# A gated cross-attention kernel: bias added into PSUM before the second half of the sum, and the last row tile weighted in pieces

**Trace summary.** One profiled execution on the slowest core, in us unless ns is written; L12 is line 12 of the kernel. 1 busy time (PEld: TensorE's weight loads), 2 busy tenths in 40 slices (PEclk: granted clock), 3 DMA queues, 4 the chain that ended last, 5 costly groups with the idle time before them and its releaser, 6 DMA issues.

```text
span 158.3 us, 1802 instructions; the slowest of 8 cores (155.5 to 158.3 us)
## 1 busy us (share of the span) xinstructions
PE 142.9 (90%) x744; PEld 122.7 (77%) x744; DVE 77.3 (49%) x95; ACT 57.8 (37%) x83; POOL 4.9 (3%) x19
## 2 busy tenths in 40 slices
PE   0099999999999999999999999999999999999900
PEld 0078888888998998888888888988898888888900
DVE  0196445988329743727197910001350833653661
ACT  3156454589138605124649700001130221313221
POOL 1000000000000000000000000000001001001110
PEclk9999999999999999999999999999999999999985
DMA  4999999999991000300005900000000110300303
GB/s 83 227 300 301 358 319 333 341 258 318 344 348 56 0 0 2 118 19 0 2 0 146 384 4 0 0 0 0 0 4 0 72 60 0 132 0 4 132 0 132
DMA packets 4616, 18.99 MB, mean 120 GB/s; under 512 B 512, under 2 KB 512, under 8 KB 3584
## 3 DMA queue, kind: packets, MB, share of 16 engines
q1 hardware_dynamic: 4320, 18.35, 34.6%
q10 hardware_dynamic: 288, 0.52, 1.9%
HBM read 16.78 MB, written 2.10 MB: 119 GB/s over the span
## 4 chain that ended last, share of the span: by engine, by line
PE 82%; DVE 7%; DMA 4%; ACT 3%; issue 1%; POOLq 0%; POOL 0%; ACTq 0%
PE psum L486 78%; DMA wt_raw<-in_wt 4%; PE psum L548 3%; DVE g_l L320 3%; ACT g_h L205 1%; DVE gate L432 1%; ACT gate L300 1%; DVE gate L438 1%; DVE row L445 1%; PE psum L578 1%; ACT gate L295 1%; DVE row L450 0%; ACT row L312 0%; DVE memt_l L320 0%; DVE row L466 0%
## 5 line engine op out<-in xcount | busy, mean ns | idle before, releaser
L486 PE MATMUL psum<-g_h,a_h 128*128 128x512 f32 (+1 forms) x72 | 26.7, 371 | 0.1
L486 PE MATMUL psum<-g_h,a_l 128*128 128x512 f32 (+1 forms) x72 | 26.4, 366 | 0.0
L486 PE MATMUL psum<-g_l,a_h 128*128 128x512 f32 (+1 forms) x72 | 26.3, 366 | 0.0
L486 PE MATMUL psum<-g_l,memt_h 128*128 128x512 f32 (+1 forms) x72 | 26.3, 366 | 0.0
L486 PE MATMUL psum<-g_h,memt_h 128*128 128x512 f32 (+1 forms) x72 | 26.3, 366 | 0.0
L486 PE MATMUL psum<-g_h,memt_l 128*128 128x512 f32 (+1 forms) x72 | 26.3, 365 | 0.0
L432 DVE TENSOR_TENSOR gate<-psum,bias 128x512 f32<-128x512 f32 (+1 forms) x9 | 5.7, 631 | 35.9 <-PE psum L486 35.9
L320 DVE TENSOR_TENSOR g_l<-g_raw,g_h 128x2048 fp32r<-128x2048 f32 x8 | 18.1, 2287 | 6.1 <-ACT g_h L205 6.1
L486 PE MATMUL psum<-wt_h,ct_h 128*128 128x512 f32 x32 | 13.1, 453 | 7.7 <-DVE wt_h L325 7.7
L295 ACT ACTIVATE gate<-gate 128x512 f32<-128x512 f32 (+1 forms) x9 | 5.3, 584 | 40.2 <-DVE gate L432 40.2
L205 ACT ACTIVATE g_h<-g_raw 128x2048 fp32r<-128x2048 f32 x8 | 15.2, 1925 | 4.5 <-DMA g_raw<-in_g 3.7
(11 more groups left out here) (65 smaller groups left out, 189.8 us busy)
## 6 DMA issues: line engine op xcount, KB each, us to landing
g_raw<-in_g SPq DMA_DIRECT2D x8, 1024.0 KB, 15.5
a_raw<-in_xt SPq DMA_DIRECT2D x4, 512.0 KB, 15.8
row<-in_x SPq DMA_DIRECT2D x4, 512.0 KB, 6.4
wt_raw<-in_wt SPq DMA_DIRECT2D x3, 512.0 KB, 9.8
out<-row SPq DMA_DIRECT2D x3, 512.0 KB, 2.6
ct_raw<-in_ct SPq DMA_DIRECT2D x4, 256.0 KB, 7.3
bias<-in_b_gate SPq DMA_DIRECT2D x1, 512.0 KB, 28.4
norm<-in_norm_w SPq DMA_DIRECT2D x1, 512.0 KB, 3.7
```

What stands on the lines that cost most here:

```text
L486: return nc.tensor.matmul(tile, a, m, start=start, stop=stop, skip_group_check=True)
```

**Old kernel.**

| quantity | value |
|---|---|
| time, median of 3 runs | 161.25 us |
| time of the profiled execution | 160.08 us |
| its span, slowest core (4) | 158.3 us |
| spans of the 8 cores | 155.5 to 158.3 us |
| busy: PE / DVE / ACT / POOL | 90% / 49% / 37% / 3% |
| chain that ended last, PE's share | 82% |
| granted TensorE clock, 0 to 151 us | 1.00 |
| last store: issue to landing (ScalarE's, SyncE's) | 2.8, 2.5 us |

**Task.**

```python
memory_proj = einsum('bme,de->bmd', memory, W_mem)
scores = einsum('bnd,bmd->bnm', hidden_states, memory_proj) / sqrt(D)
attn = softmax(scores, axis=-1)
memory_context = einsum('bnm,bmd->bnd', attn, memory_proj)
gate_input = concatenate([hidden_states, memory_context], axis=-1)
gate = sigmoid(einsum('bnf,df->bnd', gate_input, W_gate) + b_gate)
fused = hidden_states + gate * memory_context
out = fused * rsqrt(mean(square(fused), axis=-1) + 1e-6) * norm_w
```

**Change tried.** The bias is added in place in PSUM between the two parts of a unit's sum: VectorE adds it as soon as the x part is there (units 0, 2, 4, 6, 1, 3, 5, 7 in one go, unit 8 after unit 0's `add_x`), and TensorE waits for it before the memory part. The sigmoid reads PSUM itself and waits for the memory part. In the last row tile all of the weight is multiplied in by VectorE in three pieces (512, 256, 256 columns) before the root is known; the multiplication by the root is then split at column 384 (ScalarE 384 columns, VectorE 640) in place of 512. Row tile 2 is scaled in two halves around unit 6.

```diff
             def sigmoid(u):
-                g = gates[u][:, :]
-                act.wait_ge(pre_done, u + 1)
-                nc.scalar.activation(g, g, ACT.Sigmoid).then_inc(sig_done, 1)
+                _, start, stop, bk = UNITS[u]
+                act.wait_ge(gate_mm, gate_done(f"G{u}"))
+                nc.scalar.activation(gates[u][:, :], psum[:, bk, 0:stop - start], ACT.Sigmoid).then_inc(sig_done, 1)
...
-            for u in range(LAST - 1):
+            for u in range(LAST):
                 sigmoid(u)
                 square(u)
-            sigmoid(LAST - 1)
             sigmoid(LAST)
-            square(LAST - 1)
...
-            nc.scalar.activation(row[:, n, HALF[0]], row[:, n, HALF[0]], ACT.Copy, scale=rstd[:, n:n + 1]
+            nc.scalar.activation(row[:, n, :SPLIT], row[:, n, :SPLIT], ACT.Copy, scale=rstd[:, n:n + 1]
...
-            def pre(u):
+            def add_bias(u):
+
                 _, start, stop, bk = UNITS[u]
-                dve.wait_ge(gate_mm, gate_done(f"G{u}"))
-                if u == 0:
-                    dve.wait_ge(bias_in, DMA)
-                nc.vector.tensor_tensor(gates[u][:, :], psum[:, bk, 0:stop - start], bias[:, start:stop], ALU.add
-                                        ).then_inc(pre_done, 1)
+                dve.wait_ge(gate_mm, gate_done(f"F{u}"))
+                nc.vector.tensor_tensor(psum[:, bk, 0:stop - start], psum[:, bk, 0:stop - start], bias[:, start:stop],
+                                        ALU.add).then_inc(bias_added, 1)
...
-            def scale(n, first):
+            def scale(n, cols):
                 dve.wait_ge(rstd_done, n + 1)
-                nc.vector.scalar_tensor_tensor(row[:, n, first:], row[:, n, first:], rstd[:, n:n + 1], norm[:, first:],
+                nc.vector.scalar_tensor_tensor(row[:, n, cols], row[:, n, cols], rstd[:, n:n + 1], norm[:, cols],
                                                ALU.mult, ALU.mult).then_inc(scaled, 1)
 
-            for u in range(LAST - 1):
-                pre(u)
-                if u in (2, 4):
-                    scale(u // 2 - 1, 0)
-                elif u == 6:
-                    scale(2, 0)
+            def weigh(n, cols):
+                nc.vector.tensor_tensor(row[:, n, cols], row[:, n, cols], norm[:, cols], ALU.mult
+                                        ).then_inc(weighted, 1)
+
+            dve.wait_ge(bias_in, DMA)
+            for u in BIAS_ORDER[:-1]:
+                add_bias(u)
+            dve.wait_ge(norm_in, DMA)
+            n = NT - 1
+            for u in range(LAST - 2):
                 gate_mem(u)
                 add_x(u)
                 if u == 0:
-                    dve.wait_ge(norm_in, DMA)
-
-            n = NT - 1
-            dve.wait_ge(sq_done, 7)
-            nc.vector.tensor_tensor(row[:, n, HALF[0]], row[:, n, HALF[0]], norm[:, HALF[0]], ALU.mult
-                                    ).then_inc(weighted, 1)
-            pre(LAST - 1)
+                    add_bias(LAST)
+                if u in (2, 4):
+                    scale(u // 2 - 1, slice(0, D))
+            scale(2, HALF[0])
+            gate_mem(LAST - 2)
+            add_x(LAST - 2)
+            scale(2, HALF[1])
             gate_mem(LAST - 1)
             add_x(LAST - 1)
-            pre(LAST)
+
+            dve.wait_ge(sq_done, LAST - 1)
+            weigh(n, HALF[0])
+            dve.wait_ge(sq_done, LAST)
+            weigh(n, slice(512, 768))
             gate_mem(LAST)
             add_x(LAST)
...
-            scale(n, BANK)
+            weigh(n, slice(768, D))
+            dve.wait_ge(weighted, 3)
+            dve.wait_ge(rstd_done, NT)
+            nc.vector.tensor_scalar(row[:, n, SPLIT:], row[:, n, SPLIT:], rstd[:, n:n + 1], None, ALU.mult
+                                    ).then_inc(scaled, 1)
...
                 pe.wait_ge(memt_low, 4 * b + 4)
                 pe.wait_ge(g2_low, 2 * h + 2)
+                pe.wait_ge(bias_added, biased(u))
...
-            pe.wait_ge(pre_done, 1)
+            pe.wait_ge(sig_done, 1)
             over_x(8)
```

More of the change, by code:

```diff
@@ L89, in build, with biased @@
                       "G7", "G8"]
+        BIAS_ORDER = [0, 2, 4, 6, 1, 3, 5, 7, 8]
+        SPLIT = 384
+        def biased(u):
+            return BIAS_ORDER.index(u) + 1
         def gate_done(name):
@@ L124, in build @@
         memt_mm, memt_high, memt_low = sem("memt_mm"), sem("memt_high"), sem("memt_low")
-        gate_mm, pre_done, sig_done, gm_done = sem("gate_mm"), sem("pre_done"), sem("sig_done"), sem("gm_done")
+        gate_mm, bias_added, sig_done, gm_done = sem("gate_mm"), sem("bias_added"), sem("sig_done"), sem("gm_done")
         added, sq_done, guarded_done, rstd_done = sem("added"), sem("sq_done"), sem("guarded_done"), sem("rstd_done")
@@ L167, in _ @@
             for n in range(NT - 1):
-                sp.wait_ge(scaled, n + 1)
+                sp.wait_ge(scaled, n + 1 if n < 2 else 4)
                 sp.dma_start(out[:, n, :], row[:, n, :]).then_inc(out_done, DMA)
-            sp.wait_ge(scaled, NT)
-            sp.dma_start(out[:, NT - 1, HALF[1]], row[:, NT - 1, HALF[1]]).then_inc(out_done, DMA)
+            sp.wait_ge(scaled, NT + 1)
+            sp.dma_start(out[:, NT - 1, SPLIT:], row[:, NT - 1, SPLIT:]).then_inc(out_done, DMA)
             sp.wait_ge(out_done, (NT + 1) * DMA)
@@ L311, in _ @@
             act.wait_ge(rstd_done, NT)
-            nc.scalar.activation(row[:, n, HALF[0]], row[:, n, HALF[0]], ACT.Copy, scale=rstd[:, n:n + 1]
+            nc.scalar.activation(row[:, n, :SPLIT], row[:, n, :SPLIT], ACT.Copy, scale=rstd[:, n:n + 1]
                                  ).then_inc(first_scaled, 1)
             act.wait_ge(first_scaled, 1)
-            act.dma_start(out[:, n, HALF[0]], row[:, n, HALF[0]]).then_inc(out_done, DMA)
+            act.dma_start(out[:, n, :SPLIT], row[:, n, :SPLIT]).then_inc(out_done, DMA)
         @block.vector
```

**Predicted.** TensorE was taken to bound the kernel, leaving only its 7.6 us tail to gain from. Terms -1.03 + 0.3 - 0.13 gave about -0.9 us, so 160.4 us, range 159.3 to 161.3.

**Outcome.** Run time went down by 0.65%.

| | before | after |
|---|---|---|
| time, median | 160.34 us | 159.14 us |
| ratio after / before | | 0.9935, 95% interval 0.9911 to 0.9959 |
| span of the profiled execution, slowest core | 158.3 us (core 4) | 157.5 us (core 2) |
| last matmul's end to the span's end, median of the 8 cores | 7.48 us | 6.48 us |

The kernel became faster by 0.65%, about 1.0 us of 160.34; the medians themselves lie 1.20 us apart. They are over 11 runs each; before the change three runs alone had given 161.25 us.

The account below looks back on a forecast made before the run.

Parts of the forecast that it names:

- TensorE gets no new wait: From TensorE's first matmul to its last: no new waits expected, since the eight early bias adds fit VectorE's idle 91.5 to 109.5 us.
- The product with memory starts 1.03 us sooner: Tail, unit 8: sigmoid right after the last matmul, so VectorE's product with memory starts at 151.19 instead of 152.22 us.
- The last weight piece holds GpSimd's power for 0.3 us: Last row tile: GpSimd's 0.55 us power is held up behind VectorE's 0.43 us weight product, losing 0.3 us.
- The row from which the term was taken: Profile row before the change: GpSimd addition begun beside a 0.69 us VectorE product took 0.70 us; others of its line 0.19.
- ScalarE's scaling gains 0.13 us: End of the last row tile: ScalarE's final scaling of 384 columns in place of 512 (0.72 us) gains about 0.13 us.
- VectorE's 640 columns: End of the last row tile: scaling 640 columns without a second tensor should take 0.5 to 0.8 us, about as 512 did.
- Sum of the tail: Behind the last matmul: -1.03 + 0.3 - 0.13 = about -0.9 us, with the stores staying near 2.8 us.
- the level: Time of the kernel before, 161.25 us from three runs, from which about 0.9 us was taken to forecast 160.4 us.

**Why the direction and the size were right and the time fell outside the range.**

The main cause of the measured outcome, 0.65% or about 1.0 us, is that VectorE's bias add of the last unit no longer stands between the last matmul and its sigmoid, and unit 7's no longer holds VectorE up there. Unit 8's product with the memory context starts 0.45 us after the last matmul in place of 1.50, and ScalarE's last store is issued 3.35 us after it in place of 4.41. With the bias adds moved into PSUM alone the store was issued after 3.34 us and the kernel took 0.9927 of the time before (0.9906 to 0.9948). With the end of the last tile alone, the weights ahead and 384 and 640 columns in place of 512 and 512, but the last 512 columns weighted in one product, it took 1.0016 (0.9985 to 1.0046).

- TensorE gets no new wait: right. On all eight cores its waits name no bias add, and the adds lie in VectorE's idle time from 91 us on.
- The product with memory starts 1.03 us sooner: right; 1.05 us, on all eight cores within 0.01 us. With unit 8's add alone put back behind the matmuls the product started 0.95 us after the last one; with unit 8's add alone moved ahead, 0.61 us after it. Both halves of the term, the add and the busy VectorE, are thus real.
- The last weight piece holds GpSimd's power for 0.3 us: right in kind, too large. The power took 0.67 in place of 0.55 us, 0.12 us more. The 0.3 us would be right if the power could do nothing before the product's end; it ended 0.41 us after that end (153.18 against 152.77), so the first 0.14 us of its own 0.55 us were not held. The row from which the term was taken had shown as much: the addition of 0.19 us that took 0.70 beside a product ended 0.05 us after the product (149.75 against 149.70), so of it too 0.14 us were not held. The Trainium skill, "SBUF — State Buffer", section "Who interferes with whom", says that a VectorE instruction with two SBUF inputs contends with a GpSimd instruction that reads SBUF, that this is an exclusive lock, and that the order of issue decides which of the two is blocked. The order is borne out by the rows: the power was held where the product had begun 0.16 us before it, and took its 0.55 us where it began 0.03 us before a product. A lock over the whole instruction is not what they show: the held power ran 0.14 us beside the product, and the product of 512 columns that began 0.03 us after the power took 0.70 us, where such a product takes 0.69.
- ScalarE's scaling gains 0.13 us: right within 0.02 (0.72 to 0.61 us). VectorE's 640 columns took 0.55 us, in the range of 0.5 to 0.8. The Trainium skill, "VectorE: DVE Perf Modes", section "Mode 2×_2P — use both read ports for one tensor", has it that a float32 `tensor_scalar` goes at twice the pace of a `tensor_tensor`. The rows fit it: products of two tensors took 0.69 us for 512 columns and 0.42 for 256, so at their pace, about 1.05 ns a column, 640 columns would be 0.67 us without any fixed part, and with one tensor they took 0.55 in all. That the pace is just double, one size can't show.
- Sum of the tail: -0.9 us was forecast; measured -1.05 + 0.12 - 0.11 = -1.04 us up to ScalarE's store (4.41 to 3.35 us, 1.06), and -1.00 us to the end of the span, the stores having taken 0.06 us longer by the median of the cores.
- The step that failed is the level from which the sum was taken: 161.25 us, the median of only three runs that lay between 160.53 and 162.06. Over 11 runs the kernel before took 160.34 us. The forecast of 160.4 us was 1.26 us above the 159.14 that came, which lie 0.16 us below the lower bound of 159.3; 0.91 us of that is the level, and the rest is the change, 1.20 us between the medians (about 1.0 by the ratio) in place of 0.9. From 160.34 us the same sum gives 159.4. The profiled execution's 160.08 us had been a sign that the three runs lay high, and it was left out of the sum and of the range. Why the first three runs lay high, no run shows.

**What to carry to other kernels.**

Read what stands between the last matmul and the last store in microseconds after the last matmul's end: here the product came 1.05 us sooner and the store 1.06 us. An addend that is known beforehand can go into PSUM between two parts of an accumulation, if the adding engine is idle there and TensorE waits for it before the second part. Moving the last unit's addend alone, one of nine, gave 0.63 of the 1.00 us; the rest came from clearing the unit just ahead of it. What a part of the change gains in one step (0.11 us on ScalarE) can be paid back in the step before it (0.12 us on GpSimd): the kernel without that part issued its store 3.34 us after the last matmul, the whole change 3.35.

When a forecast is a small difference, take its base from every time that there is, the profiled execution's too, and let the range hold the base's own spread.

**What the runs showed of the hardware.**

- GpSimd's one-column instruction beside VectorE's product of two SBUF tensors was slowed only where the product began first: the power took 0.67 us against 0.55 when the product had begun 0.16 us before, and 0.55 when it began 0.03 us after. The slowed one ended a fixed time after the product, however long the overlap: additions of 0.19 us, stretched to 0.22, 0.43 and 0.70 us, ended 0.04 to 0.06 us after it, and the power of 0.55 us 0.40 to 0.42 us after it, on every core that shows such an overlap. Both are their own time less 0.14 us.
- ScalarE's sigmoid of 256 columns took 0.38 us out of PSUM and 0.42 us out of SBUF; 512 columns 0.60 and 0.63. This small gain had not been forecast. VectorE's bias add took 0.69 us for 512 columns whether it wrote to SBUF or back to PSUM, and 0.42 and 0.43 us for 256.
- The cores of one execution differ more by when TensorE starts and ends than by their tail: before the change the first matmul began between 4.89 and 7.75 us and the last ended between 148.08 and 150.72 us, while the tails lay between 7.42 and 7.58 us. After it the tails lay between 6.39 and 6.93 us, by how long the last stores took to land, while ScalarE's store was issued 3.34 to 3.36 us after the last matmul on all eight. So the time up to that issue shows a difference of 0.1 us in one execution, where the kernel's time needs many runs to show 1 us.
